# Three expert stages with two tiles ahead of the remaining router scores, and a feed-forward stage whose first unit projects over four PSUM banks

## The chip, the cores and the metric

The kernel runs on one core of one Trainium2 chip. The metric is the device time of one execution in microseconds (us), as the median of three runs. Smaller is better.

## What is computed

Eight sequences of 512 tokens with 128 channels go through four layers. Each layer is an attention and a feed-forward part, and after each part stands `x = layernorm(x + part(x))`. The feed-forward parts of layers 0 to 2 are mixtures of experts, that of layer 3 is a local-attention transformer block of its own. Cut to what matters here:

```python
# layer 0 (E=8, K=2), layer 1 (E=8, K=2, with a gated shared expert), layer 2 (E=32, K=4)
logits = xf @ Wr + expert_bias                       # router scores, all 4096 tokens
top_v, top_i = jax.lax.top_k(logits, K)
rw = zeros_like(logits).at[arange(T)[:, None], top_i].set(softmax(top_v))
h = silu(einsum('td,edf->tef', xf, Wg)) * einsum('td,edf->tef', xf, Wu)
out = einsum('te,ted->td', rw, einsum('tef,efd->ted', h, Wd))     # every expert, weighted by the router

# layer 3, two local layers, 8 heads of 64, window 64
q, k, v = split(shift_token(x) @ wqkv, 3)
q, k = l2norm(q) * q_scale, l2norm(k) * k_scale      # norm over each head's 64 channels
q, k = rotary_xpos(q, k)
x = x + local_attention(q, k, v) @ wo
x = x + (a * gelu(g)) @ w2 + b2                      # a, g from a layer norm of shift_token(x)
```

## The kernel before

Activations lie with channels on the 128 partitions and tokens along the free dimension, as eight batches of 512 tokens (`X[:, b, :]`). The stages run one after the other: a0, m0, a1, m1, a2, m2, a3, f3, each followed by a layer norm. Each engine (TensorE, VectorE, ScalarE, GpSimd, and SyncE for DMAs) runs its own program in order, and semaphores tie them together. PSUM is eight banks of 512 float32 columns, `PS[:, 0..7, :]`.

**Expert stage** (`moe`, for m0, m1, m2). The hidden units of all experts are cut into `NT` tiles of 128 (5, 14 and 24 for the three stages). For batch b and tile f, g counts b * NT + f. On TensorE, `enter(b, f)` multiplies the gate (L521) and the up weights (L525) into banks g % 2 and 2 + g % 2, and `down(g)` (L533) follows two tiles later (`LAG`). ScalarE applies Silu to the gate (L593). VectorE multiplies by the up product (`prod`, L686) and by the router's weight of that expert, spread over partitions (`hid`, L693). The spread rows come by DMA: `turn(b)` (L515) transposes a batch's weights, ScalarE's `keep_rows` (L569) copies them, SyncE writes them to DRAM and reads them back with broadcast (L485, L492).

The router's scores are 32 small matmuls (`scores(n)`, L539), each of 128 tokens, in float32 and so two passes each. The first four (`FIRST`, batch 0) go to bank 3, the other 28 (`REST`) to banks 4 and 5. VectorE's `judge` (with ScalarE's `squash`) turns logits into values, `pick` finds the top K, `mark` and `weigh` make the weights. Before the change the order at a stage's start is: on TensorE the four first scores, 16 more, `turn(0)`, the last 12, and then the tiles; on ScalarE `squash` of the first group, `keep_rows(0)`, `squash` of the rest, and then the tiles' Silu; on VectorE the first group's `judge`, `pick(0)`, `mark(0)`, `weigh(0)`, the rest's `judge`, and then the tiles. `PICK, MARK, WEIGH, TURN` (L428) say behind which tile of a batch the next batch's steps stand.

**Last feed-forward stage** (`local_ffn`). A unit is one batch of one of the two local layers; there are 16. A unit has eight tiles m of queries and keys. For each tile TensorE projects (`project`, L2483), VectorE multiplies by sine and cosine (`cross` L2721, `keep_straight` L2730), ScalarE squares (`square`, L2635), TensorE sums the squares of each head into the same bank (`norm_sums`, L2488), ScalarE takes Ln and Exp of it (`invert_norm`, L2625 and L2627), SyncE swaps rows of the sine product with four DMAs (L2403), GpSimd adds (`rotate`, L2454), and VectorE multiplies the result by the norm (`normalise`, L2740). Two banks, 4 + m % 2, hold the tiles. `project` waits for `qk_ready`, which `normalise` of the tile two back sets. The engines walk through steps (a period of eight steps for each unit); `tiles_from(period, n, back)` says which tile a step handles, so that unit 0's tiles 0 to 7 and unit 1's tiles 0 and 1 stand in the ten steps ahead of unit 0's attention. In a step TensorE projects, then does attention work of other units, and the step's last instruction is `norm_sums` of the same tile. Banks 0 and 1 hold attention scores, bank 2 the turned probabilities, bank 3 their products with v, banks 6 and 7 the rest.

Of the kernel before, what the change touches and what calls it, by code (L numbers as in the profile page):

```python
# [10 lines left out]
ALU = mybir.AluOpType  # L11
# [3 lines left out]
P = 128  # L15
# [396 lines left out]
def moe(nc, tag, X, Y, PS, C, W, kind, E, K, sizes, ring, scratch, ahead=None):  # L412
# [15 lines left out]
    PICK, MARK, WEIGH, TURN = (0, 0, 1, 3) if NT == 5 else (0, 1, 2, 4)  # L428
# [13 lines left out]
    with ExitStack() as ctx:  # L442
# [65 lines left out]
        def _(pe):  # L508
# [35 lines left out]
            for n in range(TT, 5 * TT):  # L544
                scores(n)
            turn(0)
            for n in range(5 * TT, NTOK):
                mm = scores(n)
            mm.then_inc(logits_ready, 1)
            for b in range(NB):  # L550
                for f in range(NT):
                    enter(b, f)
                    if b * NT + f >= LAG:
                        down(b * NT + f - LAG)
                    if f == TURN and b + 1 < NB:
# [7 lines left out]
        def _(act):  # L563
# [21 lines left out]
            keep_rows(0)  # L585
            squash(1, REST)
            for b in range(NB):
                for f in range(NT):
                    g = b * NT + f
                    act.wait_ge(gate_ready.sem, gate_ready.at(b, f + 1))  # L590
                    if g >= 3:
                        act.wait_ge(prod_ready.sem, prod_ready.at(b, f - 2))
                    act.activation(silu[:, g % 3, :], PS[:, (b * NT + f) % 2, :], ACT.Silu).then_inc(silu_ready.sem, 1)  # L593
                    if f == TURN and b + 1 < NB:
                        keep_rows(b + 1)
                    if ahead:
                        ahead.scalar(act, g - ahead.at * NT)

        @block.vector
        def _(dve):  # L600
# [77 lines left out]
            judge(1, REST)  # L678
            if kind == "top_softmax":
                dve.wait_ge(exp_out, 2)  # L680
            for b in range(NB):
                for f in range(NT):
# [13 lines left out]
                    if f == KEEP and b >= 1:  # L696
                        add_x(b - 1)
                    if b + 1 < NB:
                        if f == PICK:
                            pick(b + 1)  # L700
                        if f == MARK:
                            mark(b + 1)
                        if f == WEIGH:
                            weigh(b + 1)
# [1536 lines left out]
def local_ffn(nc, tag, X, Y, PS, C, W):  # L2241
# [8 lines left out]

    HID_T = 3
# [5 lines left out]
    with ExitStack() as ctx:  # L2257
# [91 lines left out]
        def tile_before(u, m, back):  # L2349
            at = u * TILES + m - back  # L2350
            return (at // TILES, at % TILES) if at >= 0 else None

# [112 lines left out]
        def _(pe):  # L2465
# [11 lines left out]
            def project(u, m):  # L2477
                if m == 0:
                    pe.wait_ge(h_ready[u % 3].sem, h_ready[u % 3].at(u // 3, 32))
                before = tile_before(u, m, 2)  # L2480
                if before:
                    pe.wait_ge(qk_ready.sem, qk_ready.at(before[0], before[1] + 1))
                pe.matmul(PS[:, 4 + m % 2, :], w(u, "qk")[:, bass.ts(ORDER[m], P)], h[:, u % 3, :],  # L2483
                          start=True, stop=True).then_inc(projected.sem, 1)

            def norm_sums(u, m):
                pe.wait_ge(sq_ready.sem, sq_ready.at(u, m + 1))
                pe.matmul(PS[:, 4 + m % 2, :], W["head_ones"], sq[:, m % 2, :], start=True, stop=True)\  # L2488
# [109 lines left out]
            for period in PERIODS:  # L2598
                for n in range(HALVES):
                    if half_at(period, n, -1):  # L2600
                        turn(*half_at(period, n, -1))
                    for u, m in tiles_from(period, n, 0):
                        project(u, m)
                    if half_at(period, n, 1):
# [9 lines left out]
                    for u, m in tiles_from(period, n, 0):  # L2614
                        norm_sums(u, m)

        @block.scalar
        def _(act):
# [3 lines left out]
            def invert_norm(u, m):  # L2622
                bank = PS[:, 4 + m % 2, :]
# [5 lines left out]
            def square(u, m):  # L2629
# [5 lines left out]
                act.activation(sq[:, m % 2, :], PS[:, 4 + m % 2, :], ACT.Square).then_inc(sq_ready.sem, 1)  # L2635
# [65 lines left out]
        def _(dve):  # L2701
# [13 lines left out]
            def cross(u, m):  # L2715
# [5 lines left out]
                dve.scalar_tensor_tensor(crossed[:, g % 2, :], PS[:, 4 + m % 2, :], factor(u, m), tab,  # L2721
                                         ALU.mult, ALU.mult).then_inc(crossed_ready.sem, 1)

            def keep_straight(u, m):
# [5 lines left out]
                dve.scalar_tensor_tensor(straight[:, g % 3, :], PS[:, 4 + m % 2, :], factor(u, m), tab,  # L2730
                                         ALU.mult, ALU.mult).then_inc(straight_ready.sem, 1)

            def normalise(u, m):
# [6 lines left out]
                dve.scalar_tensor_tensor(to, PS[:, 4 + m % 2, :], 1e12, straight[:, g % 3, :], ALU.min, ALU.mult)\  # L2740
# [447 lines left out]
```

## Time and profile before

| what | us |
|---|---|
| median of three runs | 4445.44 |
| lowest and highest run | 4441.48, 4445.78 |
| the profiled execution | 4440.82 |
| its span in the profile | 4438.9 |
| TensorE matmul, busy | 3842.9 (87%) |
| VectorE, busy | 3104.5 (70%) |
| ScalarE, busy | 2740.2 (62%) |
| GpSimd, busy | 1609.6 (36%) |

The profile is one execution. In its timeline a line is a start time, a length, an engine, a source line, an operation, what it writes and reads, shapes and a count; in brackets stands the idle time of the engine before it and who ended it. PE is TensorE, PEld its weight loads, DVE VectorE, ACT ScalarE, POOL GpSimd, SP SyncE. A float32 matmul appears as two passes (x2). A table by stretch gives, for each stretch of time, the busy time of each engine and the clock that TensorE was granted as a share of full speed (1.00 is 2.4 GHz, 0.50 is 1.2 GHz).

### The profile page before, as it was taken

The numbers are of one execution on the slowest core, as the hardware profiler recorded it, in microseconds if no ns is written. First come the engines' busy times: TensorE is split into PE (matmuls) and PEld (weight loads), VectorE is DVE, ScalarE is ACT, GpSimd is POOL, SyncE is SP. The second block draws the span as 40 slices with busy tenths as digits, with TensorE's granted clock in tenths as the row PEclk, the third lists the DMA queues.
The fourth block names the chain that finished last, engine by engine and source line by source line (L and its number), as shares of the span: only waits on it lengthen the run. The fifth ranks groups of instructions, "written<-read, shape, count | busy, mean of one in ns | idle before, by whom it ended". The sixth has DMA issues, their size and how long they took to land. (4 is left out here: it accounts for less than half of the span.)

```text
span 4438.9 us, 70056 instructions
## 1 busy us (share of the span) xinstructions
PE 3842.9 (87%) x24474; PEld 1546.7 (35%) x24474; DVE 3104.5 (70%) x4838; ACT 2740.2 (62%) x4401; POOL 1609.6 (36%) x1140
## 2 busy tenths in 40 slices
PE   5678777777999999997999988888888689999997
PEld 0122222224434444443544432222222244444443
DVE  5899999996566664554555568888888266666664
ACT  7999999995335553225222227777778466666664
POOL 7999999994222320000200001121110133333331
PEclk9999999998899998999999998999999799999999
DMA  1221333324132313331333320111110132222221
GB/s 69 39 40 43 61 60 61 61 39 79 61 79 45 57 23 94 102 92 59 113 103 103 96 69 25 25 26 37 34 27 1 65 77 69 71 68 72 69 71 39
DMA packets 225119, 268.86 MB, mean 61 GB/s; under 512 B 94952, under 2 KB 134248, under 8 KB 223984
## 3 DMA queue, kind: packets, MB, share of 16 engines
q1 hardware_dynamic: 224752, 264.11, 24.4%
q8 instruction: 213, 3.49, 0.3%
q14 instruction: 154, 1.26, 0.1%
HBM read 164.63 MB, written 36.45 MB: 45 GB/s over the span
## 5 line engine op out<-in xcount | busy, mean ns | idle before, releaser
L1772 POOL TENSOR_TENSOR a_dmg<-a_d_pad 128x1856 f32<-128x1856 f32 (+3 forms) x256 | 1002.5, 3968 | 36.1 <-PE PS L1879 20.9
L1452 ACT ACTIVATE a_probs<-PS 128x512 f32<-128x512 f32 x1024 | 539.6, 604 | 223.7 <-PE PS L1290 222.4
L2081 DVE SCALAR_TENSOR_TENSOR a_bond<-a_a_pad,a_pos,PS 128x512 f32<-128x512 f32 (+3 forms) x1024 | 665.5, 715 | 0.3 <-PE PS L1879 0.3
L1501 DVE TENSOR_REDUCE a_mx<-PS 128x2 f32<-128x1024 f32 x512 | 602.1, 1219 | 57.2 <-PE PS L1277 47.8
L593 ACT ACTIVATE m_silu<-PS 128x512 f32<-128x512 f32 x344 | 205.3, 597 | 632.3 <-PE PS L521 629.1
L1961 ACT ACTIVATE a_dmg<-a_dmg,w_a 128x1856 f32<-128x1856 f32 (+3 forms) x256 | 489.5, 1912 | 3.8 <-POOL a_dmg L1772 3.8
L1953 ACT ACTIVATE a_bond<-a_bond 128x1856 f32<-128x1856 f32 (+3 forms) x256 | 466.6, 1823 | 25.9 <-DVE a_bond L2081 24.7
L686 DVE TENSOR_TENSOR m_prod<-m_silu,PS 128x512 f32<-128x512 f32 x344 | 236.3, 687 | 300.8 <-PE PS L525 289.4
L1879 PE MATMUL PS<-a_dmg,w_a 128*32 128x480 f32 (+3 forms) x2048 | 278.3, 616 | 136.8 <-ACT a_dmg L1961 136.5
L1879 PE MATMUL PS<-a_bond,w_a 128*32 128x480 f32 (+3 forms) x2048 | 280.9, 622 | 120.7 <-ACT a_bond L1953 107.8
L521 PE MATMUL PS<-X,w_m 128*128 128x512 f32 x688 | 356.2, 600 | 1.4 <-ACT m_silu L593 1.4
L525 PE MATMUL PS<-X,w_m 128*128 128x512 f32 x688 | 354.6, 597 | 0.5 <-DVE m_prod L686 0.5
L533 PE MATMUL PS<-m_hid,w_m 128*128 128x512 f32 x688 | 350.9, 593 | 0.0
L1301 PE MATMUL PS<-a_probs,a_v_aug 128*32 128x512 f32 x2048 | 285.8, 631 | 11.5 <-ACT a_o_raw L1423 11.5
L1003 ACT ACTIVATE a_probs<-PS 128x512 f32<-128x512 f32 (+1 forms) x384 | 183.9, 524 | 156.8 <-PE PS L882 156.3
L2454 POOL TENSOR_TENSOR f_straight<-f_straight,f_swap 128x512 f32<-128x512 f32 x128 | 162.3, 1268 | 309.1 <-DMA f_swap<-f_crossed 304.2
L693 DVE TENSOR_TENSOR m_hid<-m_prod,m_spread 128x512 f32<-128x512 f32 x336 | 238.8, 711 | 48.2 <-DMA m_spread<-scratch 2.8
L1277 PE MATMUL PS<-a_k_str,a_q_str 32*128 32x512 bf16 x1024 | 197.8, 397 | 72.8 <-ACT a_inv L1428 14.9
L1046 DVE TENSOR_REDUCE a_mx<-PS 128x2 f32<-128x1024 f32 (+3 forms) x256 | 204.7, 821 | 74.5 <-PE PS L862 63.9
L1290 PE MATMUL PS<-a_q_max,a_k_str 32*128 32x512 bf16 x1024 | 236.5, 394 | 22.4 <-ACT a_probs L1452 11.1
L1232 POOL TENSOR_TENSOR a_neg_max<-a_mx,a_nil 128x16 bf16<-128x16 f32 x64 | 16.7, 261 | 611.4 <-DVE a_mx L1501 611.4
L2446 POOL TENSOR_TENSOR f_probs<-f_probs,f_inv_tot 128x512 f32<-128x512 f32 x128 | 133.0, 1039 | 276.7 <-DVE f_inv_tot L2759 276.6
(308 smaller groups left out, 6337.4 us busy)
## 6 DMA issues: line engine op xcount, KB each, us to landing
f_swap<-f_crossed SPq DMA_DIRECT2D x512, 64.0 KB, 2.0
m_spread<-scratch SPq DMA_DIRECT2D x152, 192.0 KB, 2.7
m_spread<-scratch SPq DMA_DIRECT2D x208, 128.0 KB, 2.9
scratch<-a_probs SPq DMA_DIRECT2D x64, 256.0 KB, 9.5
f_v_even<-f_v SPq DMA_DIRECT2D x128, 128.0 KB, 2.3
strip_scratch<-a_parts SPq DMA_DIRECT2D x96, 128.0 KB, 2.3
m_spread<-scratch SPq DMA_DIRECT2D x48, 256.0 KB, 3.3
m_spread<-scratch SPq DMA_DIRECT2D x144, 64.0 KB, 2.7
```

Of the source, the lines that this page charges most:

```text
L521: pe.matmul(PS[:, (b * NT + f) % 2, :], W["gate"][:, bass.ts(f, P)], X[:, b, :], start=True, stop=True).then_inc(gate_ready.sem, 1)
L525: pe.matmul(PS[:, 2 + (b * NT + f) % 2, :], W["up"][:, bass.ts(f, P)], X[:, b, :], start=True, stop=True).then_inc(up_ready.sem, 1)
L533: pe.matmul(PS[:, 6 + b % 2, :], W["down"][:, bass.ts(f, P)], hid[:, g % 3, :], start=(f == 0), stop=(f == NT - 1)).then_inc(hid_used.sem, 1)
L693: dve.tensor_tensor(hid[:, g % 3, :], prod[:, g % 2, :], spread[:, g % ring, :] if pieces(f) else plain[:, :], ALU.mult)\
L1301: mm = pe.matmul(PS[32 * j:32 * j + 32, 7, :], v_aug[:, st, 4 * j + g // 2, :], probs[:, step % RING, j, :], start=(st == 0), stop=(st == ...
L1452: act.activation(probs[:, step % RING, j, :], PS[:, 4 + v % 3, :], ACT.Exp)\
L1501: dve.tensor_reduce(mx[:, g % 2, tt, 2 * pr:2 * pr + 2], PS[:, bank:bank + 2, :], AX, ALU.max, negate=True).then_inc(maxed.sem, 1)
L1772: return pool.tensor_tensor(dmg[:, n % RING, :, t0:], later, own, ALU.subtract)
L1879: mm = pe.matmul(PS[32 * c:32 * c + 32, bank, t0:], W[wname][:, 32 * k:32 * k + 32], data[:, n % RING, c, t0:], start=(k == 0), stop=(k == 3))
L1953: act.activation(bond[:, n % RING, :, t0:], bond[:, n % RING, :, t0:], GATE)\
L1961: act.activation(dmg[:, n % RING, :, t0:], dmg[:, n % RING, :, t0:], GATE, bias=W["b_dmg"])\
L2081: m = dve.scalar_tensor_tensor(bond[:, n % RING, c, t0:], a_pad[:, g, d + t0:d + T], pos[:, d:d + 1], PS[:, OWN + g, t0:], ALU.add, ALU.su ...
```

## The change

In `moe`, tiles 0 and 1 of batch 0 enter TensorE behind the first four scores, with `turn(0)` between them, and all 28 remaining scores stand behind tile 1. ScalarE's `keep_rows(0)` goes behind Silu of tile 0 and the remaining `squash` behind Silu of tile 1. VectorE's `judge` of the rest goes behind tile 0 (NT = 5) or tile 1 (else), and where NT is not 5 `pick`, `mark`, `weigh` and `turn` of the next batch stand one tile later.

In `local_ffn`, unit 0's tiles go over four banks (4, 5, 2, 3), their projections wait for the tile four back, and in unit 0 `norm_sums` of a tile stands in the next step, behind the projection of the next tile. All later units are as before.

```diff
-    PICK, MARK, WEIGH, TURN = (0, 0, 1, 3) if NT == 5 else (0, 1, 2, 4)
+    JUDGE, PICK, MARK, WEIGH, TURN = (0, 0, 0, 1, 3) if NT == 5 else (1, 1, 2, 3, 5)
...
             mm.then_inc(logits_ready, 1)
-            for n in range(TT, 5 * TT):
-                scores(n)
+            enter(0, 0)
             turn(0)
-            for n in range(5 * TT, NTOK):
+            enter(0, 1)
+            for n in range(TT, NTOK):
                 mm = scores(n)
             mm.then_inc(logits_ready, 1)
             for b in range(NB):
                 for f in range(NT):
-                    enter(b, f)
+                    if b * NT + f >= 2:
+                        enter(b, f)
...
             squash(0, FIRST)
-            keep_rows(0)
-            squash(1, REST)
...
+                    if g == 0:
+                        keep_rows(0)
+                    if g == 1:
+                        squash(1, REST)
...
             weigh(0)
-            judge(1, REST)
-            if kind == "top_softmax":
-                dve.wait_ge(exp_out, 2)
...
+                    if g == JUDGE:
+                        judge(1, REST)
+                    if kind == "top_softmax" and g == WEIGH:
+                        dve.wait_ge(exp_out, 2)
...
+        def qk_bank(u, m):
+
+            return (4, 5, 2, 3)[m % 4] if u == 0 else 4 + m % 2
...
-                before = tile_before(u, m, 2)
+                before = tile_before(u, m, 4 if u == 0 else 2)
...
                     for u, m in tiles_from(period, n, 0):
                         project(u, m)
+                    for u, m in tiles_from(period, n, 1):
+                        if u == 0:
+                            norm_sums(u, m)
...
                     for u, m in tiles_from(period, n, 0):
-                        norm_sums(u, m)
+                        if u > 0:
+                            norm_sums(u, m)
```

The other lines of the diff put `qk_bank(u, m)` in place of `4 + m % 2` in `project`, `norm_sums`, `invert_norm`, `square`, `cross`, `keep_straight` and `normalise`.

## Rows read from the trace of the kernel before

**Rows 1.** The page, costliest groups: busy us, mean ns, then idle before by releaser.
```profile
L521 PE MATMUL PS<-X,w_m 128*128 128x512 f32 x688 | 356.2, 600 | 1.4 <-ACT m_silu L593 1.4
```

**Rows 2.** Table by stretch, first expert stage: length, busy us by engine, clock, DMA share, GB/s.
```profile
1140.00:1142.00 2.00, 1.57 (x12) 1.60 (x13) 0.28 (x2) 0.00 (x0) 0.88 (x3) 0.87 0.00 0
...
1156.00:1158.00 2.00, 2.00 (x3) 0.67 (x2) 0.31 (x1) 1.54 (x2) 0.00 (x0) 0.50 0.54 167
1158.00:1160.00 2.00, 2.00 (x5) 0.91 (x4) 1.79 (x12) 0.60 (x1) 0.77 (x1) 0.86 0.00 0
```

**Rows 3.** Timeline of the first expert stage's start.
```profile
1140.43 7.72 PE L539 MATMUL PS<-w_m,X 128*128 128x8 f32 x40 [3.58 <-PEq L72]
...
1144.51 0.19 DVE L634 TENSOR_TENSOR m_wt<-m_wt,m_sums 128x32 f32<-128x32 f32 x1
...
1148.60 5.25 PEld L539 LDWEIGHTS PS<-w_m,X 128*128 128x128 f32 x24
...
1153.79 2.06 PE L521 MATMUL PS<-X,w_m 128*128 128x512 f32 x2
...
1154.83 0.39 DVE L650 TENSOR_TENSOR m_score<-m_vals,m_tot 128x224 f32<-128x224 f32 x1
...
1155.66 1.28 ACT L593 ACT_TABLE_LOAD   x1
...
1159.09 0.37 DVE L613 MAX8 m_top<-m_vals 128x8 f32<-128x8 f32 x4
...
1160.34 0.74 DVE L621 TENSOR_SCALAR m_marked<-m_marked 128x32 f32<-128x32 f32 x1
...
1162.24 1.02 PE L521 MATMUL PS<-X,w_m 128*128 128x512 f32 x2
```

**Rows 4.** Table by stretch, score passes alone (L539): PE and PEld busy, clock.
```profile
1140.40:1141.50 1.10, 1.07 (x10) 1.10 (x10) 0.99 0.00 0
```

**Rows 5.** Second expert stage: three timeline lines, one line of the table by stretch.
```profile
1704.70 8.67 PE L539 MATMUL PS<-w_m,X 128*128 128x9 f32 x40 [3.57 <-PEq L72]
...
1710.28 0.17 DVE L629 COPY m_wt<-m_score 128x4 f32<-128x4 f32 x1
...
1719.01 2.06 PE L521 MATMUL PS<-X,w_m 128*128 128x512 f32 x2
...
1724.00:1726.00 2.00, 2.00 (x4) 0.74 (x3) 0.88 (x7) 0.60 (x1) 0.00 (x0) 0.71 1.04 223
```

**Rows 6.** Timeline of the last stage's first two tiles.
```profile
3503.82 2.05 PE L2483 MATMUL PS<-f_h,w_f 128*128 128x512 f32 x2 [0.31 <-DVE f_bias L2707]
3505.98 0.75 DVE L2721 SCALAR_TENSOR_TENSOR f_crossed<-PS,f_scale,w_f 128x512 f32<-128x512 f32 x1 [2.26 <-PE PS L2483]
...
3507.56 0.60 ACT L2635 ACTIVATE f_sq<-PS 128x512 f32<-128x512 f32 x1 [8.05 <-DVE f_straight L2730]
...
3508.21 2.07 PE L2488 MATMUL PS<-f_sq,w_f 128*128 128x512 f32 x2 [2.34 <-ACT f_sq L2635]
...
3510.08 1.91 PE L2483 MATMUL PS<-f_h,w_f 128*128 128x512 f32 x2
...
3510.84 1.26 POOL L2454 TENSOR_TENSOR f_straight<-f_straight,f_swap 128x512 f32<-128x512 f32 x1 [10.54 <-DMA f_swap<-f_crossed]
3510.94 0.58 ACT L2627 ACTIVATE PS<-PS 128x512 f32<-128x512 f32 x1
3512.03 0.75 DVE L2721 SCALAR_TENSOR_TENSOR f_crossed<-PS,f_scale,w_f 128x512 f32<-128x512 f32 x1 [4.64 <-PE PS L2483]
...
3513.36 0.68 DVE L2740 SCALAR_TENSOR_TENSOR f_q<-PS,f_straight 128x512 f32<-128x512 f32 x1
```

**Rows 7.** Unit 1's first two sine steps (timeline), and line L2403's own view.
```profile
3550.12 0.75 DVE L2721 SCALAR_TENSOR_TENSOR f_crossed<-PS,f_scale,w_f 128x512 f32<-128x512 f32 x1 [3.14 <-PE PS L2483]
...
3556.03 0.75 DVE L2721 SCALAR_TENSOR_TENSOR f_crossed<-PS,f_scale,w_f 128x512 f32<-128x512 f32 x1 [3.91 <-PE PS L2483]
...
L2403 SPq DMA_DIRECT2D f_swap<-f_crossed x512: 507/591/1902, 3506.8 to 4329.2; - x171
```

More of the change, by code:

```diff
@@ L2479, in project @@
                     pe.wait_ge(h_ready[u % 3].sem, h_ready[u % 3].at(u // 3, 32))
-                before = tile_before(u, m, 2)
+                before = tile_before(u, m, 4 if u == 0 else 2)
                 if before:
                     pe.wait_ge(qk_ready.sem, qk_ready.at(before[0], before[1] + 1))
-                pe.matmul(PS[:, 4 + m % 2, :], w(u, "qk")[:, bass.ts(ORDER[m], P)], h[:, u % 3, :],
+                pe.matmul(PS[:, qk_bank(u, m), :], w(u, "qk")[:, bass.ts(ORDER[m], P)], h[:, u % 3, :],
                           start=True, stop=True).then_inc(projected.sem, 1)
@@ L2487, in norm_sums @@
                 pe.wait_ge(sq_ready.sem, sq_ready.at(u, m + 1))
-                pe.matmul(PS[:, 4 + m % 2, :], W["head_ones"], sq[:, m % 2, :], start=True, stop=True)\
+                pe.matmul(PS[:, qk_bank(u, m), :], W["head_ones"], sq[:, m % 2, :], start=True, stop=True)\
                   .then_inc(summed.sem, 1)
@@ L2622, in invert_norm @@
             def invert_norm(u, m):
-                bank = PS[:, 4 + m % 2, :]
+                bank = PS[:, qk_bank(u, m), :]
                 act.wait_ge(summed.sem, summed.at(u, m + 1))
@@ L2634, in square @@
                     act.wait_ge(summed.sem, summed.at(before[0], before[1] + 1))
-                act.activation(sq[:, m % 2, :], PS[:, 4 + m % 2, :], ACT.Square).then_inc(sq_ready.sem, 1)
+                act.activation(sq[:, m % 2, :], PS[:, qk_bank(u, m), :], ACT.Square).then_inc(sq_ready.sem, 1)
             def exps(u, n):
@@ L2720, in cross @@
                 tab = W["sin"][:, bass.ts(ORDER[m] // 4, T)]
-                dve.scalar_tensor_tensor(crossed[:, g % 2, :], PS[:, 4 + m % 2, :], factor(u, m), tab,
+                dve.scalar_tensor_tensor(crossed[:, g % 2, :], PS[:, qk_bank(u, m), :], factor(u, m), tab,
                                          ALU.mult, ALU.mult).then_inc(crossed_ready.sem, 1)
@@ L2729, in keep_straight @@
                 tab = W["cos"][:, bass.ts(ORDER[m] // 4, T)]
-                dve.scalar_tensor_tensor(straight[:, g % 3, :], PS[:, 4 + m % 2, :], factor(u, m), tab,
+                dve.scalar_tensor_tensor(straight[:, g % 3, :], PS[:, qk_bank(u, m), :], factor(u, m), tab,
                                          ALU.mult, ALU.mult).then_inc(straight_ready.sem, 1)
@@ L2739, in normalise @@
                 to = q[:, u % 2, i, :] if i < 4 else k[:, u % 2, i - 4, 64:64 + T]
-                dve.scalar_tensor_tensor(to, PS[:, 4 + m % 2, :], 1e12, straight[:, g % 3, :], ALU.min, ALU.mult)\
+                dve.scalar_tensor_tensor(to, PS[:, qk_bank(u, m), :], 1e12, straight[:, g % 3, :], ALU.min, ALU.mult)\
                    .then_inc(qk_ready.sem, 1)
```

## The prediction

> **What bounds the kernel now.** I read the page first, then the stretches that the change touches: the start of the three expert stages (their first instruction at 1140.4, 1704.7 and 2110.3 us) and the first 55 us of the last feed-forward stage (from 3498 us), each in the timeline and in the busy-time table by stretch, which also gives TensorE's granted clock. Times in the text are those of the trace, in us.
>
> In the expert stages TensorE is the bound. Over all 344 tiles the gate matmuls waited 1.4 us for another engine [rows 1], and a tile at full clock is six 512-column passes of 0.43 (two passes took 1.02, the second starts 0.43 after the first) [rows 3]. So nothing that VectorE or ScalarE does sooner shortens such a stage; only TensorE's idle time and its clock count. What the reader is to see at the start: there is no idle time to fill. 40 score passes run back to back, then the turn, then 24 score passes, then tile 0 [rows 3]. But the clock falls to 0.50 (1.2 GHz) while the scores run, after a pause of TensorE at the end of the layer norm, and comes back to 1.00 (2.4 GHz) only behind some 5 us of 512-column passes: a mean of 0.86 over 1158 to 1160 puts the rise at 1158.56, 4.8 behind the first of them [rows 2, 3]; in the second stage, 0.71 over 1724 to 1726 puts it at 1725.16, 6.15 behind [rows 5]. At the low level two passes take 2.06 instead of 1.02, one about 0.86, and a score pass 5.25/24 = 0.22 [rows 3] instead of 1.10/10 = 0.11 [rows 4].
>
> In the last stage's first unit the eight query and key tiles run almost one after another. Tile 0: projection to 3505.87, crossed, straight, square, sums to 3510.28, and only then the projection of tile 1, whose sine step starts at 3512.03 [rows 6]. TensorE does nothing between a projection and the square of the same tile (2.34 here) [rows 6]. Unit 1's first sine step starts at 3550.12 [rows 7], so eight tiles take 3550.12 - 3505.98 = 44.1, 5.5 each. No engine is full; it is the order that bounds.
>
> **The change, part by part. The last stage.** Projections of unit 0 go over four banks and wait for the tile four back; the sums of tile m stand behind the projection of m+1. Removed: the projection no longer waits for the square and sums of the tile before. What is late next has two candidates.
>
> The first is the swap loop. Cross of tile m to the end of POOL's addition: 3510.84 + 1.26 - 3505.98 = 6.12, of which 4.1 is the four SP issues and their landing [rows 6]. The normalise step of m, 0.68 [rows 6], stands on VectorE ahead of the cross of m+2, so two tiles cannot take less than 6.12 + 0.68 + 0.05 = 6.85, 3.4 each. SP's own queue has room: four issues of 0.59 (0.63 apart, to be safe 2.5 a tile) [rows 7] against 3.4.
>
> The second is the chain on ScalarE: sums 2.07, Ln and Exp to 3511.52, so 1.24 behind the sums, square 0.60, and two hand-overs of 0.05 [rows 6]: 4.0 a tile with the clock low, about 3.1 with it high, where sums take one microsecond less. I take the swap loop, because at 3.4 a tile TensorE holds four passes, 3.4 at the low level, and would run them back to back, as it did before its clock rose in the expert stage [rows 2].
>
> Walked through: cross of tile 0 stays at 3505.98, tile 2 at 3512.8, tile 6 at 3505.98 + 3 x 6.85 = 3526.5, its normalise ends at 3533.4. Unit 1 keeps the old rule, so its first projection waits there; with 2.1 for it the sine step of unit 1's tile 0 starts at 3535.5. Behind that projection now stand the sums of tile 7 (1.9, to 3537.4), then Ln and Exp (3538.65), the square of unit 1's tile 0 (3539.3), and from the start of its sums to the end of the next projection 3.78 as in 3508.21 to 3511.99 [rows 6]: 3543.1, against 3556.03 [rows 7]. **Sum: -12.9.** All later work of the stage hangs on this step (the first attention scores are queued behind that projection), so I let the gain through to the end. Bounds: with the ScalarE chain at 4.0 tile 6 comes 3.5 later, -9.5; with the clock high in the hand-over to unit 1, three pairs of passes save 0.9 each, -15.6. Banks 2 and 3 cost nothing: their own users, the turn and the products, come after both projections of unit 1, which wait for the last two normalise steps. The instructions are the same in number.
>
> **The expert stages.** Moved: eight passes of tiles 0 and 1 from behind the scores to ahead of 28 of them; the remaining VectorE judging behind tile 0 or 1; two more table loads on ScalarE (Silu, Exp or Sigmoid, Silu), 1.28 each [rows 3]. TensorE's work is the same, so a stage changes only by clock and waits.
>
> Clock: after the change the eight passes start some 1 us into the stage, where the clock is about to fall or low. They cost 0.43 more each than at the high level, 3.4 a stage. The slow start behind the scores is not saved: then tiles 2 and 3 pay it. Against this stands a credit: if the eight passes (6.9 at the low level, with the turn between) raise the clock, score passes behind them run at 0.11 instead of 0.22 until it falls again. All 56 would save 6.0, and the second tile 1.7: -4.3 for the best stage. The worst: 3.4, a wait of 0.7, and a slow start behind the scores that is 1.35 longer, as the second stage's was than the first's, which costs half of that: +4.8. I take +0.5, close to the middle, since a rise 4.8 to 6.15 behind the first 512-column pass falls into the second early tile; with half of the scores behind it still fast, a stage comes out near zero.
>
> Waits: the turn needs the weights of batch 0. In the first stage they are ready at 1144.70, 4.3 behind the first score [rows 3]; TensorE arrives after 8 x 0.11 + 4 x 0.86 = 4.3: none. In the second stage the copy to the weights ends at 1710.45 [rows 5], 5.8 behind 1704.7; TensorE arrives at 8 x 0.22 + 3.4 = 5.2: 0.6. Behind the scores: VectorE's judging now starts at their end and stands ahead of tile 1's product (first stage) or tile 2's. Judging ended at 1155.22, 1.4 behind the first gate pass at 1153.79, and picking and marking took 1159.09 to 1161.08 [rows 3], together 3.4; TensorE needs that product, 0.7 more, only behind eight passes, 3.4 even at full clock. So nothing while the clock is low there, at most 0.7 else. The Silu table load behind the remaining squash delays silu of tile 2 to some 3.5 behind the scores; the gate that needs its buffer is twelve passes away. The spread DMAs on SP start earlier with the turn, and no tile of theirs is used sooner. **Sum: 3 x 0.5 + 0.6 = +2.1, with 0.3 for the product +2.4**, from -12.9 to +14.4.
>
> **Base.** The profiled execution took 4440.82 against its span of 4438.9; the median of the three runs is 4445.44, the runs lie 4.3 apart. I start from the middle of both, 4443.1. 4443.1 - 12.9 + 2.4 = 4432.6, rounded to 4433.
>
> **The rivals.**
> A, the slow clock is paid twice. If the eight early passes never raise the clock in time, each stage loses 3.4: 4443.1 - 12.9 + 10.2 + 0.6 = 4441. For it: in no stage of before is the clock high between the first and the last score behind the fall [rows 2]. Against it: two whole tiles of 512-column passes are more than what raised it. The Trainium skill ("TensorE: Matmul & The Clock Gate", HAM oscillation) tells of a kernel in which the clock fell in every wait and the slow start was paid at each; by that rule this rival is the forecast, and 10 us go back. The trace agrees with the slow start at one place for each stage; no run yet shows it twice.
> B, the clock comes up in the first or second early tile in all stages: 3 x -3.5 for the expert stages, 4443.1 - 12.9 - 10.5 + 0.6 = 4420.
> C, slower than before: the early tiles find the clock low, the scores keep it low, and the second slow start falls at its dearest, 4.8 a stage, 14.4 in all, with the last stage at its least, -9.5: 4443.1 + 4.9 = 4448. It decides from 4.3 a stage, the gain of 12.9 shared by three. For it stands the rise in the profile, which does not come at a fixed pass; against it, that all three must go the same way.
> D, the last stage doesn't overlap: swaps of two tiles on SP at once land so much later that a tile stays at 5.5. Then 4443.1 + 2.4 = 4445.5. Against it: 0.9 us of SP's queue stays free in each tile [rows 7].
>
> **How the numbers follow.** Forecast 0.62, A 0.17, B 0.09, C 0.05, D 0.07. The forecast by itself spans 4425 to 4441. The range 4423 to 4446 takes in A, D and the upper part of B, and leaves C and the rest of B out. About 0.2% (8.9 us) is what a measurement can tell from no change: below 4436.6 lie B and most of the forecast, 0.65; above 4454 lies none of the cases, and 0.03 is left for what I don't see; within, 0.32.
>
> **What would show it.** Right, if the sine steps of unit 0 stand 3.4 apart in pairs (two in 6.85), unit 1's second sine step comes 37 instead of 50 behind the first of unit 0, and the sums' wait for the square shrinks. Wrong, if they stand 4 or 5.5 apart, or if the later units give time back. In the expert stages: the granted clock by stretch from the first score to the third tile, and no wait of TensorE for the products there; a clock that is low over the whole stretch is rival A, and a wait of the up matmul for tile 1's product would be a cost that I left out.

## The result and the profile after

The changed kernel takes 4422.47 us (median of ten runs, 4412.80 to 4436.08) against 4445.61 for the kernel before (ten runs beside it, 4441.48 to 4452.80): a ratio of 0.9949, with a 95% interval of 0.9941 to 0.9957, or 23.1 us less. The forecast was 4433, that is 10.5 less than its own base of 4443.1, so the direction held and a little under half of the gain was forecast. The measured median lies 0.5 below the lower end of the range. The profiled execution took 4420.82, its span is 4418.9.

To see where the time went I cut both traces into stages, each from the end of the last VectorE instruction of the layer norm ahead of it to the first TensorE instruction of the layer norm behind it. The last column says whether the change touched the code of that stage.

| stage | before, us | after, us | difference | code |
|---|---|---|---|---|
| m0 (5 tiles) | 129.55 | 126.45 | -3.1 | changed |
| m1 (14 tiles) | 310.67 | 307.80 | -2.9 | changed |
| m2 (24 tiles) | 521.80 | 517.20 | -4.6 | changed |
| a3 | 829.2 | 833.8 | +4.6 | the same |
| f3 (last stage) | 916.1 | 899.35 | -16.8 | changed |

So the three expert stages gave 10.6 where a loss of 2.4 was forecast, and the last stage gave 16.8 where 12.9 was. The stage a3 holds the same instructions in all kernels of this document, and its length lay between 827.0 and 839.8 in twelve profiles. The traces tell what it goes with. In the shortest (ffn_alone, first line) TensorE spent 89.7 us of a3 at 1.2 GHz, in the longest (extra_passes, second line) 126.4, by the traces' clock records, while its idle time in a3 stayed between 109 and 112 us in all twelve. Over the twelve, a us more at the low level goes with 0.34 us more length. Why the low time differs stays open. The lines are from the table by stretch (length, then busy us of PE, PEld, DVE, ACT and POOL, clock, DMA share, GB/s):

```profile
2650.70:3477.70 827.00, 714.20 (x4761) 186.07 (x4761) 675.43 (x650) 593.00 (x1131) 143.96 (x294) 0.95 0.10 24
2649.60:3489.40 839.80, 727.73 (x4761) 186.29 (x4761) 675.65 (x650) 593.28 (x1131) 144.38 (x294) 0.92 0.10 23
```

A single profile therefore can't place a few us of the whole time. A changed stage varies too: the first stage, with the code of after in seven kernels, took 125.7 to 129.1.

**Last stage.** Sine steps of unit 0's tiles 0, 2, 4, 6 and 7, then unit 1's tiles 0 and 1, in the timeline of the kernel after. The rows of before are [rows 6, 7].

```profile
3502.76 0.75 DVE L2734 SCALAR_TENSOR_TENSOR f_crossed<-PS,f_scale,w_f 128x512 f32<-128x512 f32 x1 [2.26 <-PE PS L2492]
...
3509.60 0.74 DVE L2734 SCALAR_TENSOR_TENSOR f_crossed<-PS,f_scale,w_f 128x512 f32<-128x512 f32 x1
...
3516.34 0.74 DVE L2734 SCALAR_TENSOR_TENSOR f_crossed<-PS,f_scale,w_f 128x512 f32<-128x512 f32 x1
...
3523.07 0.74 DVE L2734 SCALAR_TENSOR_TENSOR f_crossed<-PS,f_scale,w_f 128x512 f32<-128x512 f32 x1
3525.60 0.74 DVE L2734 SCALAR_TENSOR_TENSOR f_crossed<-PS,f_scale,w_f 128x512 f32<-128x512 f32 x1
3532.11 0.75 DVE L2734 SCALAR_TENSOR_TENSOR f_crossed<-PS,f_scale,w_f 128x512 f32<-128x512 f32 x1 [2.23 <-PE PS L2492]
3537.59 0.75 DVE L2734 SCALAR_TENSOR_TENSOR f_crossed<-PS,f_scale,w_f 128x512 f32<-128x512 f32 x1 [1.86 <-PE PS L2492]
```

Tiles 0, 2, 4 and 6 start at 3502.76, 3509.60, 3516.34 and 3523.07, so two tiles take 6.84, 6.74 and 6.73. What sets this distance is the step ahead of each of these crosses, VectorE's normalise, which waits for GpSimd's addition:

```profile
3508.99 0.69 DVE L2753 SCALAR_TENSOR_TENSOR f_q<-PS,f_straight 128x512 f32<-128x512 f32 x1 [3.50 <-POOL f_straight L2463]
```

Unit 1's first projection waits for the normalise of tile 6, and by the table by stretch TensorE's clock is at 1.00 through the loop, falls in that wait and comes back:

```profile
3530.02 2.04 PE L2492 MATMUL PS<-f_h,w_f 128*128 128x512 f32 x2 [3.75 <-DVE f_q L2753]
```
```profile
3504.00:3527.00 23.00, 13.08 (x27) 4.37 (x26) 13.54 (x21) 11.54 (x21) 7.59 (x6) 1.00 0.31 78
3527.00:3534.00 7.00, 3.75 (x4) 1.17 (x4) 2.10 (x3) 1.20 (x3) 2.53 (x2) 0.54 0.18 44
3534.00:3545.00 11.00, 8.10 (x55) 3.42 (x56) 6.01 (x10) 7.67 (x23) 3.54 (x3) 0.98 0.24 61
```

In the kernel before, the stretch up to unit 1's second sine step had a mean clock of 0.60 while its tiles stood 5.5 apart:

```profile
3504.00:3556.00 52.00, 32.61 (x40) 9.80 (x42) 17.46 (x26) 15.85 (x27) 11.23 (x9) 0.60 0.18 46
```

The higher clock is not what sets the new distance. In ffn_alone (experiment 1), which has the same last stage, the clock was low until 7.4 behind unit 0's first sine step, and yet tiles 0, 2, 4 and 6 stand 6.84, 6.72 and 6.73 apart. Its clock there:

```profile
3506.00:3513.00 7.00, 6.28 (x8) 1.83 (x7) 3.44 (x6) 2.27 (x4) 1.26 (x1) 0.50 0.30 75
```

**Expert stages.** TensorE's timeline at the start of the first stage (compare [rows 3]), and the start of the remaining scores in the second and third:

```profile
1143.68 1.85 PE L539 MATMUL PS<-w_m,X 128*128 128x8 f32 x8 [3.57 <-PEq L72]
1145.38 2.05 PE L521 MATMUL PS<-X,w_m 128*128 128x512 f32 x2
1147.23 1.62 PE L525 MATMUL PS<-X,w_m 128*128 128x512 f32 x2
1148.68 0.60 PE L515 MATMUL PS<-w_const,m_wt 128*8 128x128 f32 x4
1149.12 1.02 PE L521 MATMUL PS<-X,w_m 128*128 128x512 f32 x2
...
1150.84 7.94 PE L539 MATMUL PS<-w_m,X 128*128 128x8 f32 x56
1158.63 2.05 PE L521 MATMUL PS<-X,w_m 128*128 128x512 f32 x2
...
1713.26 7.23 PE L539 MATMUL PS<-w_m,X 128*128 128x9 f32 x56
...
2115.50 6.78 PE L539 MATMUL PS<-w_m,X 128*128 128x32 f32 x56
```

The gate of tile 0 takes 2.05, that of tile 1 takes 1.02: the clock has come back between the two. The 56 passes that follow take 7.94, 7.23 and 6.78, where the 24 passes at the low level took 5.25 in [rows 3], which would be 12.2 for 56. In the table by stretch of the first stage (against [rows 2]) the clock comes back, stays for a while and falls again under the scores:

```profile
1146.00:1148.00 2.00, 2.00 (x3) 0.67 (x2) 1.76 (x18) 1.62 (x3) 0.00 (x0) 0.50 0.00 0
1148.00:1150.00 2.00, 2.00 (x9) 0.85 (x8) 1.16 (x4) 1.06 (x2) 0.00 (x0) 0.90 0.00 0
...
1152.00:1154.00 2.00, 2.00 (x21) 2.00 (x20) 0.00 (x0) 0.08 (x1) 0.00 (x0) 1.00 0.39 119
1154.00:1156.00 2.00, 2.00 (x17) 2.00 (x16) 0.69 (x1) 0.00 (x0) 0.29 (x1) 0.81 0.59 202
1156.00:1158.00 2.00, 2.00 (x12) 2.00 (x11) 0.00 (x0) 0.00 (x0) 1.51 (x1) 0.50 0.55 200
```

Read the same way from the trace's clock records for all three stages, in us behind the stage's first score, TensorE had its low level (1.2 GHz) in these stretches:

| stage | before | after |
|---|---|---|
| m0 | 1.0 to 18.1 | 0 to 4.7, and 11.6 to 18.4 |
| m1 | 0 to 20.5 | 0 to 6.8, and 13.6 to 20.4 |
| m2 | 0.6 to 17.6 | 0.4 to 7.2, and 14.1 to 17.5 |

Apart from 0.33 us ahead of the turn in the second stage TensorE has next to no idle time there, and its passes take twice as long at the low level (2.05 against 1.02 for two), so a us at the low level costs half a us. The low time fell by 17.1 - 11.5 = 5.6, by 20.5 - 13.6 = 6.9 and by 17.0 - 10.2 = 6.8, half of which is 2.8, 3.5 and 3.4, in all 9.7. The stages became 3.1, 2.9 and 4.6 shorter, in all 10.6.

### The profile page after: what moved, and what is told of

The parts are those of the page before. It is cut to its first block and busy times, and to the rows that moved or that the text cites. A ratio compares the mean times of both kernels' runs of the same rounds, so it can differ in the third digit from the quotient of the medians.

```text
span 4418.9 us, 70062 instructions
## 1 busy us (share of the span) xinstructions
PE 3828.6 (87%) x24474; PEld 1532.1 (35%) x24474; DVE 3100.5 (70%) x4838; ACT 2747.3 (62%) x4407; POOL 1609.4 (36%) x1140
## 5 line engine op out<-in xcount | busy, mean ns | idle before, releaser
L1305 PE MATMUL PS<-a_probs,a_v_aug 128*32 128x512 f32 x2048 | 285.3, 630 | 11.6 <-ACT a_o_raw L1427 11.6
L1294 PE MATMUL PS<-a_q_max,a_k_str 32*128 32x512 bf16 x1024 | 235.7, 394 | 21.6 <-ACT a_probs L1456 10.1
## 6 DMA issues: line engine op xcount, KB each, us to landing
scratch<-a_probs SPq DMA_DIRECT2D x64, 256.0 KB, 10.8
```

Source lines behind the costliest of these rows:

```text
L1305: mm = pe.matmul(PS[32 * j:32 * j + 32, 7, :], v_aug[:, st, 4 * j + g // 2, :], probs[:, step % RING, j, :], start=(st == 0), stop=(st == ...
```

## The experiments

Two questions were open. Does the gain of the expert stages come from the clock, or from the new order itself (work at the stage's start that others wait for)? And which part of the last stage's change carries its gain? Each median stands beside that of the kernel before that was run with it. A ratio is worked out from all runs of both, so it need not be that of the two medians.

**1 and 2. One part of the change alone.** ffn_alone takes the expert stages back to the old order, moe_alone takes the last stage back (two banks, sums in the same step).

```diff
 # ffn_alone, against the kernel after
-            enter(0, 0)
+            for n in range(TT, 5 * TT):
+                scores(n)
             turn(0)
-            enter(0, 1)
-            for n in range(TT, NTOK):
+            for n in range(5 * TT, NTOK):
...
 # moe_alone, against the kernel after
-                before = tile_before(u, m, 4 if u == 0 else 2)
+                before = tile_before(u, m, 2)
...
-                    for u, m in tiles_from(period, n, 1):
-                        if u == 0:
-                            norm_sums(u, m)
```

> The last stage's part of the change alone. Theory 1 (the swap loop sets the pace, and the clock is high in the hand-over to unit 1): the last stage 15 to 17 us shorter as in the profile of after (916.1 to 899.4), expert stages as before; time 4429 to 4431. Theory 2 (the recorded sum): 12.9 us, 4432.7. If the two parts of the change help each other, it comes out under half of the whole difference of 23 us.

> The expert stages' part alone. Theory 1 (the two early tiles raise TensorE's clock in time for the scores, in most executions): 6 to 10 us shorter, 4435 to 4439, with the clock at 1.00 for the first half of the 56 score passes in each stage. Theory 2 (the recorded +2.4: the profile of after was a lucky one): 4444 to 4450, and the clock low through the scores in at least one stage of the profile.

Measured: ffn_alone 4426.29 against 4443.74, ratio 0.9958 [0.9945, 0.9970], 17.5 less; moe_alone 4437.35 against 4443.74, ratio 0.9988 [0.9979, 0.9998], 6.4 less. Together 23.8, against 23.1 for the whole change: the parts add up. The interval of moe_alone reaches from 0.9 to 9.3 us less, so its time alone shows the gain of the expert stages only just. In the profiles, ffn_alone has the expert stages of before (129.6, 309.0, 522.7) and the last stage of after (899.05), moe_alone has 125.9, 309.0 and 519.5 (7.6 less than before in sum) and a last stage of 916.3. The expert stages of after stand in five of the kernels here (after, moe_alone, late_norm, two_banks, same_step); by their profiles the three stages sum to 951.5 to 955.7, that is 6.3 to 10.6 less than before, and all five are below before (962.0) and ffn_alone (961.4). The median of moe_alone, 6.4, lies at the lower end of that. The prediction had a loss.

**3. Work added, clock left to itself.** extra_passes is the kernel before with eight 512-column passes behind the first four scores of each expert stage. Nobody reads what they compute. If the order alone mattered they would only cost; if the clock does, they can pay for themselves.

```diff
 # extra_passes, against the kernel before
             mm.then_inc(logits_ready, 1)
+            for i in range(4):
+                pe.matmul(PS[:, i % 2, :], W["gate"][:, bass.ts(i % 2, P)], X[:, 0, :], start=True, stop=True)
             for n in range(TT, 5 * TT):
```

> The kernel before with eight more 512-column passes in each expert stage, behind the first four scores, whose results nobody reads; all tiles stay behind the scores. It gives the score passes a raised clock without moving any tile. Theory 1 (the clock is what the expert stages gain from): the extra work of 3.4 to 6.9 us a stage is mostly paid back by faster score passes, so 0 to +3 us a stage, 4445 to 4454. Theory 2 (the gain comes from tiles, Silu and products that start earlier on other engines; the clock does nothing): no pay-back, +5 to +6.9 a stage, 4460 to 4466.

TensorE's timeline of extra_passes in the first stage, and its table by stretch:

```profile
1143.90 5.08 PE L545 MATMUL PS<-X,w_m 128*128 128x512 f32 x8
1148.82 3.63 PE L539 MATMUL PS<-w_m,X 128*128 128x8 f32 x32
...
1152.74 4.38 PE L539 MATMUL PS<-w_m,X 128*128 128x8 f32 x24
1156.97 2.05 PE L521 MATMUL PS<-X,w_m 128*128 128x512 f32 x2
```
```profile
1146.00:1150.00 4.00, 4.00 (x18) 2.29 (x17) 0.92 (x5) 0.00 (x0) 0.00 (x0) 0.91 0.00 0
```

The added passes take 5.08, and the last score starts only 14.0 to 14.6 behind the first one in the three stages, against 13.2 to 14.1 before: 32 score passes now take 3.63, 0.113 each. The clock came back 4.0, 4.8 and 5.3 behind the first score. In this profile the three expert stages sum to 961.7 against 962.0 before, with 24 passes more. From the first score on, the low level lasts 34.1 us in the three stages instead of 54.6. Half of the difference, 10.3, is what the 24 passes cost at 0.43 each, also 10.3. The stages thus tell for the clock. The median doesn't show that: 4453.85 (4439.11 to 4461.82) is 10.1 above that of before, the ratio is 1.0012 [1.0000, 1.0023], some 5 us slower. The runs fall into two groups, five from 4439 to 4448 and six from 4454 to 4462. In the profiled run, 4455.11, the longer stages are a3 (839.8) and f3 (918.2), whose code was not touched; in a3 TensorE spent 126.4 us at the low level, against 95.3 in the kernel before. Why it did stays open.

**4. The same early tiles, pulled apart.** apart keeps the two tiles and the turn ahead of most scores, but puts scores between the gate and the up matmul of each tile and between the tiles.

```diff
 # apart, against the kernel after; enter issues `between` behind its gate matmul
-            enter(0, 0)
+            enter(0, 0, range(TT, TT + 6))
+            for n in range(TT + 6, TT + 12):
+                scores(n)
             turn(0)
-            enter(0, 1)
-            for n in range(TT, NTOK):
+            enter(0, 1, range(TT + 12, TT + 20))
+            for n in range(TT + 20, NTOK):
```

> The changed kernel with the gate and up matmuls of the two early tiles spread among the scores: six scores behind the first gate, six behind the first up, the turn, eight behind the second gate, eight behind the second up. The same work and nearly the same start for the other engines, but only two 512-column passes at a time. Theory 1 (clock): the clock stays at 0.50 from the stage's start past the last score, each stage 5 to 7 us longer than in the changed kernel, 4437 to 4444. Theory 2 (early start of the other engines): the expert stages keep their 3 us each, 4421 to 4426.

Its table by stretch in the first stage:

```profile
1148.00:1152.00 4.00, 4.00 (x15) 2.97 (x14) 0.73 (x2) 0.06 (x1) 0.00 (x0) 0.50 0.00 0
...
1160.00:1164.00 4.00, 4.00 (x17) 3.22 (x15) 0.69 (x1) 0.00 (x0) 1.80 (x1) 0.50 0.50 161
1164.00:1168.00 4.00, 4.00 (x8) 1.96 (x9) 3.06 (x18) 2.12 (x3) 0.00 (x0) 0.52 0.00 0
```

In the first and the third stage the clock stays at 0.50 from the first tile until behind the last score. In the second, whose first score is at 1710.91, it came back for 3.4 us, 13.3 behind that score, under the scores between the gate and the up matmul of tile 1:

```profile
1724.00:1727.00 3.00, 3.00 (x22) 2.52 (x21) 0.00 (x0) 1.77 (x2) 0.00 (x0) 0.96 0.34 109
```

The expert stages take 132.4, 310.6 and 523.6, in all 966.6: 4.6 more than before, 15.1 more than after. The low level lasts 68.0 us in them, 32.6 more than after, half of which is 16.3. The median is 4436.20 against 4443.74, ratio 0.9981 [0.9972, 0.9990], 13.7 more than the kernel after. The work is the same as in the kernel after and tiles still stand ahead of most scores, and the gain is gone with the clock. Together with extra_passes this settles the first question: the expert stages gain by the clock.

**5. No second fall.** threaded puts the remaining scores of the second and third stage in groups behind the early tiles: eight behind tile 1, eight behind tile 2, four behind each of tiles 3 to 5. It puts VectorE's and ScalarE's steps for them and the next turn four tiles later.

```diff
 # threaded, against the kernel after; LATER = 4 where NT > 5
-            for n in range(TT, NTOK):
+            for n in range(TT, NTOK if NT == 5 else TT + 8):
...
+                    if NT > 5 and b == 0 and f == 2:
+                        for n in range(TT + 8, TT + 16):
+                            scores(n)
+                    if NT > 5 and b == 0 and 3 <= f <= 5:
+                        for n in range(4 * f + 8, 4 * f + 12):
+                            mm = scores(n)
```

> The changed kernel with the 28 remaining scores of the second and third expert stage threaded between tiles: eight behind tile 1, eight behind tile 2, four behind each of tiles 3 to 5, and the judging four tiles later (the first stage, with five tiles, as in the changed kernel). Theory 1 (the clock is the currency): the fall behind the scores disappears in these two stages, which costs 6.8 us at half speed in each now, so 2.5 to 3.4 us a stage less, 4416 to 4418, and the clock stays at 1.00 from the second early tile on. Theory 2 (the down matmul of tile 0 now waits for its spread rows, and products wait for the judging): the gain is eaten by waits of TensorE, 4421 to 4428.

Table by stretch of threaded's third stage, from 2119 us, where the kernel after is in or just ahead of its second fall:

```profile
2119.00:2123.00 4.00, 4.00 (x23) 2.79 (x22) 2.10 (x4) 0.60 (x1) 1.77 (x1) 1.00 0.52 170
2123.00:2127.00 4.00, 4.00 (x16) 2.22 (x15) 2.46 (x4) 0.70 (x2) 3.65 (x3) 1.00 0.78 237
```

The second fall is gone in both stages (low only up to 7.1 and 3.9 behind the first score), and they take 304.5 and 515.15, below the 307.65 to 309.0 and 517.2 to 519.5 of the five profiles with the stages of after. The median, 4423.03 (4416.35 to 4434.78; ratio to before 0.9951 [0.9937, 0.9965]), doesn't show the 5 us: this profile, 4431.17, has 839.2 in a3 and 904.5 in f3. Undecided by the median alone; experiment 9 takes it up.

**6. The swap loop made shorter.** late_norm lets VectorE do the normalise of unit 0's tiles 0 to 5 one step later, so that it stands behind the cross of the tile two on instead of ahead of it.

```diff
 # late_norm, against the kernel after
+                    for u, m in tiles_from(period, n, 3):
+                        if u == 0 and m <= 5:
+                            normalise(u, m)
...
-                        normalise(u, m)
+                        if u > 0 or m > 5:
+                            normalise(u, m)
```

> The changed kernel with VectorE's normalise step of unit 0's tiles 0 to 5 one step later, behind the sine step of the tile two on, so that the swap loop runs over three tiles instead of two. Theory 1 (the swap loop, 6.85 for two tiles, sets unit 0's pace): tiles come at the ScalarE chain's 3.05 instead of 3.4, tile 7's sine step 2 us sooner behind tile 0's than 22.84, time 4419 to 4421. Theory 2 (the ScalarE chain or the passes set it already): no difference, 4422 to 4424.

Sine steps of its tiles 0, 2, 6 and 7, and unit 1's first two:

```profile
3504.34 0.75 DVE L2734 SCALAR_TENSOR_TENSOR f_crossed<-PS,f_scale,w_f 128x512 f32<-128x512 f32 x1 [2.26 <-PE PS L2492]
...
3509.13 0.75 DVE L2734 SCALAR_TENSOR_TENSOR f_crossed<-PS,f_scale,w_f 128x512 f32<-128x512 f32 x1 [2.05 <-DMA f_swap<-f_crossed]
...
3520.25 0.75 DVE L2734 SCALAR_TENSOR_TENSOR f_crossed<-PS,f_scale,w_f 128x512 f32<-128x512 f32 x1 [0.91 <-PE PS L2492]
3523.17 0.75 DVE L2734 SCALAR_TENSOR_TENSOR f_crossed<-PS,f_scale,w_f 128x512 f32<-128x512 f32 x1 [0.91 <-PE PS L2492]
3528.43 0.75 DVE L2734 SCALAR_TENSOR_TENSOR f_crossed<-PS,f_scale,w_f 128x512 f32<-128x512 f32 x1 [1.28 <-PE PS L2492]
3533.06 0.75 DVE L2734 SCALAR_TENSOR_TENSOR f_crossed<-PS,f_scale,w_f 128x512 f32<-128x512 f32 x1 [1.85 <-PE PS L2492]
```

The crosses of tiles 2 and 3 still wait for a swap; from tile 4 on a cross waits for its projection, and tiles stand 2.92 apart (3520.25 to 3523.17). Tile 7 comes 18.83 behind tile 0, against 22.84 in the kernel after, and unit 1's second sine step 28.7 against 34.8. So the swap loop did set the pace. Of these 6.1, 2.9 are left at the stage's last sine step, and the stage is 1.6 shorter (897.8). The median is 4417.75 against 4444.31, ratio 0.9936 [0.9923, 0.9949], 4.7 less than the kernel after; the intervals of the two kernels overlap.

**7 and 8. Banks and order, each undone alone.** two_banks keeps the later sums and gives unit 0 two banks again; same_step keeps the four banks and puts the sums back behind their own projection. One profiled run each (4431.14 and 4437.98), so only the places in the trace are compared.

```diff
 # two_banks, against the kernel after
-            return (4, 5, 2, 3)[m % 4] if u == 0 else 4 + m % 2
+            return 4 + m % 2
...
-                before = tile_before(u, m, 4 if u == 0 else 2)
+                before = tile_before(u, m, 2)
...
 # same_step, against the kernel after
-                    for u, m in tiles_from(period, n, 1):
-                        if u == 0:
-                            norm_sums(u, m)
...
-                        if u > 0:
-                            norm_sums(u, m)
+                        norm_sums(u, m)
```

> The changed kernel, but unit 0 keeps two banks and the wait for the tile two back; only the sums stand a step later. Theory 1 (the banks matter, since the projection enters the swap loop: 6.85 plus a projection of 1.1 to 2.1 for two tiles): unit 1's second sine step 38 to 42 us behind unit 0's first, against 34.8 with four banks and 50 before. Theory 2 (the later sums alone are the gain): 35.

> The changed kernel, but unit 0's sums stand in the same step as before, behind their own projection; only the four banks are left. Theory 1 (TensorE's order holds each projection behind the sums of the tile before, whatever the banks): 50 us to unit 1's second sine step, as before the change. Theory 2 (the banks alone are the gain): 35.

The first sine step and unit 1's second, in two_banks and then in same_step:

```profile
3503.42 0.75 DVE L2734 SCALAR_TENSOR_TENSOR f_crossed<-PS,f_scale,w_f 128x512 f32<-128x512 f32 x1 [2.26 <-PE PS L2492]
...
3548.76 0.75 DVE L2734 SCALAR_TENSOR_TENSOR f_crossed<-PS,f_scale,w_f 128x512 f32<-128x512 f32 x1 [1.86 <-PE PS L2492]
```
```profile
3500.78 0.75 DVE L2730 SCALAR_TENSOR_TENSOR f_crossed<-PS,f_scale,w_f 128x512 f32<-128x512 f32 x1 [2.26 <-PE PS L2492]
...
3550.83 0.75 DVE L2730 SCALAR_TENSOR_TENSOR f_crossed<-PS,f_scale,w_f 128x512 f32<-128x512 f32 x1 [3.91 <-PE PS L2492]
```

Unit 1's second sine step comes 45.3 and 50.05 behind the first step, against 50.05 before and 34.8 after. Four banks alone give nothing, since TensorE still stands at the sums of tile m ahead of the projection of m+1. The later sums alone give 4.7, where 8 to 12 were expected: the clock there has a mean of 0.66 from 3504 to 3549, and that this is the reason is not shown. Both together give 15.2. The last stage takes 909.0 and 918.5, against 916.1 before.

**9 and 10. The two improvements in one kernel, and the first stage too.** both joins threaded and late_norm. both_three also splits the first stage's remaining scores, twelve behind tile 1 and sixteen behind tile 2.

```diff
 # both_three, against both
-            for n in range(TT, NTOK if NT == 5 else TT + 8):
+            for n in range(TT, TT + (12 if NT == 5 else 8)):
...
+                        for n in range(TT + 12, NTOK) if NT == 5 else range(TT + 8, TT + 16):
+                            mm = scores(n)
```

> The changed kernel with the threaded scores of the second and third expert stage and the later normalise step of the last stage together. Theory 1 (both gains are TensorE time at different places and add): the second and third stage 304.5 and 515.2 us as in the profile of the threaded kernel, the last stage some 897 us, time 4411 to 4416. Theory 2 (the threaded kernel's median of 4423 is its true level, since what its expert stages gain is lost elsewhere): 4417 to 4420.

> The same, with the first expert stage threaded too: twelve scores behind tile 1, sixteen behind tile 2, judging at tile 2, weights at tile 3 and the next batch's turn at tile 4 (the last of five). Theory 1 (clock): the first stage's second fall to 0.50 disappears, 2 to 3 us less there than the 126 of the changed kernel. Theory 2 (batch 1's spread rows come too late for its first tile, since the turn stands one tile later): TensorE waits for the product of batch 1, and the first stage is 0 to 4 us longer.

both takes 4410.40 (4405.78 to 4422.51) against 4444.23, ratio 0.9926 [0.9914, 0.9939]: 12 less than the kernel after, with an interval clear of that of after (0.9941 to 0.9957), and the fastest here. Its stages agree: m1 304.0, m2 515.6, f3 894.4. The second and third stage thus repeat what they had in threaded. The second stage holds its clock through the scores, where the kernel after is at 0.50 (both, whose first score is at 1703.34, then after, whose first score is at 1704.86; the last rows of the two are the same 15.7 behind it):

```profile
1711.00:1715.00 4.00, 4.00 (x25) 2.81 (x23) 0.00 (x0) 0.83 (x2) 0.00 (x0) 1.00 0.38 121
1719.00:1723.00 4.00, 4.00 (x20) 2.41 (x18) 1.61 (x4) 0.69 (x2) 0.00 (x0) 1.00 1.04 269
```
```profile
1720.50:1724.50 4.00, 4.00 (x5) 1.67 (x6) 3.14 (x14) 2.29 (x3) 0.00 (x0) 0.50 1.03 245
```

both_three takes 4414.44, ratio 0.9928 [0.9916, 0.9941], no gain over both. Its first stage takes 130.15 instead of 126.1. Two things are worse there, one for each of the two theories. The clock fell twice behind the early tiles (10.8 to 14.2 and 17.6 to 21.0 behind the first score), in all 2.2 us more at the low level. And TensorE waited 2.3 us more in the stage: 1.7 instead of 0.4 at the turns, 1.0 instead of 0.5 for products, 0.5 more ahead of the layer norm (the first of two such turns of both_three, then the one of both):

```profile
1180.22 0.60 PE L516 MATMUL PS<-w_const,m_wt 128*8 128x128 f32 x4 [0.86 <-DVE m_wt L647]
```
```profile
1192.87 0.60 PE L516 MATMUL PS<-w_const,m_wt 128*8 128x128 f32 x4 [0.43 <-DVE m_wt L647]
```

Together they make 3.4 of the 4.1. Groups of twelve and sixteen scores lost the clock there; groups of four and eight behind whole tiles didn't in six stages of three kernels.

## Why the prediction was half right

**Right: the way the last stage's change works.** The forecast had two tiles in 6.85, set by the swap loop, tile 6 at +20.5 and unit 1's first sine step at +29.5. Measured: 6.84, 20.31 and 29.35. Rival D (no overlap) is out. Experiment 6 shows that the loop, not ScalarE's chain, is late there, and the 2.92 that is left without it is close to the 3.1 that was given for that chain at the high clock. That TensorE would hold its clock in the loop also held (1.00 from 3504 to 3527), though not as the forecast had it: the clock was back at 3503.6, 0.9 behind the first sine step, and from 3504 to 3527 TensorE is busy for 13.08 of 23 us, not back to back.

**Mis-sized: the hand-over to unit 1.** The step "from the start of its sums to the end of the next projection 3.78", taken from [rows 6], is a duration at the low clock, and the sums of tile 7 were put at 1.9. The path from unit 1's first sine step to its second came to 7.6 by this; the trace has 3537.59 - 3532.11 = 5.48, since the clock was back at 1.00 from 3534.3 on. The second sine step then lies 34.83 behind unit 0's first, a gain of 15.2 instead of 12.9. The lower bound of this very step, -15.6 "with the clock high in the hand-over", was the case that came. 1.7 more came from the next tile (4.11 instead of 5.79, where the clock of the kernel before was still low), which makes 16.9 of the stage's 16.8. This 1.7 is a matter of where the clock stood in that one profile of before: in moe_alone and extra_passes, whose last stage is that of before, the same step took 4.17. The forecast took the gain through to the end from the second sine step and left the next one out.

**Wrong: the expert stages.** The step that failed is "with half of the scores behind it still fast, a stage comes out near zero". What it started from held: a rise 4.8 to 6.15 behind the first 512-column pass, so 5.8 to 7.2 behind the first score, against 4.7, 6.8 and 7.2 measured. But a rise inside the second early tile leaves all 56 score passes behind it. They started at the high level in all three stages, and 41, 48 and 52 of them, not 28, began before the clock fell again; all 56 took 7.94, 7.23 and 6.78.

The other half of the bound was the second slow start, taken as up to 1.35 longer: in the kernel after it ended 18.4, 20.4 and 17.5 behind the first score, where the only one ended before (18.1, 20.5, 17.6), although TensorE had the first two tiles behind it by then. It can be later: in the other four kernels with these stages it ended between 17.9 and 22.1, their low time is 38.8 to 44.0 us against 35.4 in the kernel after, and 23 to 52 of the score passes began at the high level. Their sums lie 1.5 to 4.2 higher.

The case that came is rival B (-10.5 for the three stages), given a chance of 0.09; the trace has -10.6, the other four profiles -6.3 to -9.0, and the median of moe_alone -6.4. So the profile of the kernel after is the most favourable of the five; that it meets rival B's number so closely is chance, the sign is not. The rise came 3.9 to 7.3 us behind the first score in all 27 stages of the nine kernels with eight 512-column passes in one block, or two with the turn between, ahead of the remaining scores. It was the regular case, not the rare one.

Rival A, each slow start paid in full, has one thing right: the clock did fall a second time in each stage, and threaded shows what that costs (3.3 us in the second stage and 2.1 in the third, against the kernel after). The Trainium skill ("TensorE: Matmul & The Clock Gate", HAM oscillation) has the slow start paid at each fall. The traces agree on that, and add what the rule leaves open for this kernel: the work at the high level between two falls can pay more than the second start costs.

**Waits.** For the turn in the second stage 0.6 was forecast; the timeline has 0.33:

```profile
1710.65 1.02 PE L515 MATMUL PS<-w_const,m_wt 128*9 128x128 f32 x4 [0.33 <-DVE m_wt L632]
```

For tile 1's product 0.3 was added; by the page, the gate matmuls had no idle time left and the up matmuls waited 0.5 for products in the whole kernel, as they did before the change:

```profile
L521 PE MATMUL PS<-X,w_m 128*128 128x512 f32 x688 | 358.3, 603 | 0.0
L525 PE MATMUL PS<-X,w_m 128*128 128x512 f32 x688 | 355.8, 599 | 0.5 <-DVE m_prod L686 0.5
```

So the judging, the moved table loads and the earlier spread transfers cost TensorE next to nothing, as forecast.

## What to carry to other kernels

Where TensorE has no idle time and still has a low clock, moving work changes the time: count the time at the low level before and after, and halve the difference. In these traces dense 512-column work ahead of many small passes gave the clock back before they ran, and small passes in groups of four and eight between dense tiles kept it; scattered between half tiles, they held it down in most of the stretch. And where a price is read from rows at one clock level, check which level the place will have after the change.

## What the runs showed of the hardware

- Under the score passes (128 by 8 columns) TensorE counts as busy without a gap, 2.00 of 2.00 in each stretch of the table of the kernel after from 1152 to 1158, and yet the granted clock goes from 1.00 over 0.81 to 0.50 there. A busy TensorE alone did not hold it. It came back behind eight 512-column passes, in one block or with the turn between, in 27 of 27 stages; with scores between every two of them it came back in one of the three stages of apart, for 3.4 us.
- Eight added 512-column passes at the start of each expert stage left the three stages' sum as it was (961.7 against 962.0).
- One stage of unchanged instructions, a3, took 827.0 to 839.8 in twelve profiles, and its length went with its time at 1.2 GHz, 89.7 to 126.4 us. The runs of extra_passes go the same way: the fastest (4439.11) had a mean granted clock of 0.954, the slowest (4461.82) 0.950. A gain of 5 us in the traced stages can be lost in one median of six runs (threaded) and show in the next kernel that contains it (both).
